# Expert tiles in groups of four, with the narrow halves of the down product on two row groups

### What does this kernel compute?

```python
# x: (8, 128, 256), 1024 tokens; 64 experts, FFN = 176, TOP_K = 6
x = x + xattn(layernorm(x), ctx, ctx, ...)
h = layernorm(x)
scores = softmax(h @ gate_w.T)
topk_w, topk_ids = top_k(scores, 6); topk_w /= sum(topk_w) + 1e-20
comb[t, topk_ids] += topk_w
gu = einsum('th,efh->tef', h, w_gate_up)        # all in float32
act = silu(gu[..., :176]) * gu[..., 176:] * comb[:, :, None]
routed = einsum('tef,ehf->th', act, w_down)
shared = (silu(h @ sg.T) * (h @ su.T)) @ ws_down.T
out = x + routed + shared
```

### What was edited?

Main tiles are worked in groups of four (the first four as two pairs): gate and up of four tiles, then the four wide down products, then the four narrow ones; ScalarE takes the four results after that. The narrow products lose their padding: odd tiles keep the 48 hidden rows and the 48 weight rows on partitions 64 to 111, even tiles on 0 to 47. The results of a group lie in two halves of two PSUM banks. Overflow tiles go in pairs on TensorE. The list of overflow tiles becomes a row by two TensorE products with the identity and a VectorE copy. The scatter-add gets a bound, so that slots without a token, whose index is N or more, are left out. The two fills of the padding with zeros are gone.

```diff
+        def narrow_weights(u):
+            return WB[UG * (u % 2):UG * (u % 2) + F2, u // 2 * D:(u // 2 + 1) * D]
+        def narrow_rows(w):
+            return AC[UG * (w % 2):UG * (w % 2) + F2, QUAD + w // 2 % 2, :]
+        def result(w):
+            return PS[:, 6 + w % 2, w // 2 % 2 * D:(w // 2 % 2 + 1) * D]
...
-                sp.dma_start(WB[0:F2, u * D:(u + 1) * D], rest).then_inc(s_w[u % GRP], 16)
+                sp.dma_start(narrow_weights(u), rest).then_inc(s_w[u % GRP], 16)
...
-            sp.wait_ge(s_wbz, 1)
...
-            sp.dma_start(lst_d, LST[:]).then_inc(s_lstd, 16)
...
-            sp.dma_start(LROW[:], lst_d.rearrange("(o t) c -> o (t c)", o=1)).then_inc(s_lrow, 16)
...
-            nc.gpsimd.memset(WB[:], 0.0).then_inc(s_wbz, 1)
...
-                                        YS[:, u % YR, :], None, compute_op=ALU.add).then_inc(s_acc[j], 16)
+                                        YS[:, u % YR, :], None, compute_op=ALU.add,
+                                        bounds_check=N - 1, oob_is_err=False).then_inc(s_acc[j], 16)
...
+            def group(i, u, n=QUAD):
+                for j in range(n):
+                    step(i, u + j)
+                for j in range(n):
+                    result_out(i, u + j)
...
-                nc.scalar.activation(YS[:, u % YR, :], PS[:, 6 + u % 2, 0:D], ACT.Copy,
+                nc.scalar.activation(YS[:, u % YR, :], result(u), ACT.Copy,
                                      scale=WT[:, u % 4:u % 4 + 1]).then_inc(s_y, 1)
...
-            v.memset(AC[:], 0.0)
...
+            def list_row():
+                dve.wait_ge(s_lturn, 1)
+                v.tensor_copy(LROW[:].rearrange("o (t c) -> o c t", c=2),
+                              PS[0:1, LIST_W % 2, 256:512].rearrange("o (c t) -> o c t", c=2)).then_inc(s_lrow, 1)
...
-                ge(dve, s_d, t + (w - 1))
-                v.tensor_tensor(AC[:, w % 2, 0, :], SG[:, w % 2, 0, :], PS[:, 4 + w % 2, 0:128], ALU.mult)
-                v.tensor_tensor(AC[0:F2, w % 2, 1, :], SG[0:F2, w % 2, 1, :], PS[UG:UG + F2, 2 + w % 2, 128:256],
+                ge(dve, s_d, t + (w - QUAD + 1))
+                v.tensor_tensor(AC[:, w % QUAD, :], SG[:, w % 2, 0, :], PS[:, 4 + w % 2, 0:128], ALU.mult)
+                v.tensor_tensor(narrow_rows(w), SG[0:F2, w % 2, 1, :], PS[UG:UG + F2, 2 + w % 2, 128:256],
                                 ALU.mult).then_inc(s_act, 1)
...
-            def step(i, u):
+            def wide(i, u, first):
+                pe.wait_ge(s_act, i * U + (u + 1))
+                mm(result(u), AC[:, u % QUAD, :], WA[:, u * WROW + KD * GUW:(u + 1) * WROW], start=first, stop=False,
+                   skip_group_check=not first)
+            def narrow(u, first):
+                return mm(result(u), narrow_rows(u), narrow_weights(u), start=False, stop=True, skip_group_check=not first)
+            def group(i, u, n=QUAD):
                 t = i * U
-                gate_up(i, u + 1)
-                rows(i, u + LOOK_R)
-                pe.wait_ge(s_act, t + (u + 1))
-                ge(pe, s_y, t + (u - 1))
-                mm(PS[:, 6 + u % 2, 0:D], AC[:, u % 2, 0, :], WA[:, u * WROW + KD * GUW:(u + 1) * WROW], start=True, stop=False)
-                mm(PS[:, 6 + u % 2, 0:D], AC[:, u % 2, 1, :], WB[:, u * D:(u + 1) * D],
-                   start=False, stop=True).then_inc(s_d, 1)
+                for j in range(n):
+                    gate_up(i, u + j + 1)
+                    rows(i, u + j + LOOK_R)
+                ge(pe, s_y, t + u)
+                for j in range(n):
+                    wide(i, u + j, j < 2)
+                for j in range(n):
+                    last = narrow(u + j, j < 2)
+                last.then_inc(s_d, n)
+            def downs(t, n):
+                pe.wait_ge(s_y, t)
+                for w in range(t, t + n):
+                    wide(w // U, w % U, True)
+                for w in range(t, t + n):
+                    last = narrow(w % U, True)
+                last.then_inc(s_d, n)
+            def late_pairs(T, t=E):
+                with pe.If(T > t):
+                    ahead(t)
+                    if t + 1 < TILES - 1:
+                        with pe.If(T > t + 1):
+                            ahead(t + 1)
+                            downs(t, 2)
...
```

More of the change, by code:

```diff
@@ L47 @@
 X_HELD = 2
+QUAD = 4
+LIST_W = 6
 SORTED = B - 2
@@ L68, in program @@
     acc = [out] + [nc.dram_tensor(f"acc_{j}", [N + 128, D], f32).ap() for j in range(1, NACC)]
-    lst_d = nc.dram_tensor("tile_list", [128, 2], i32).ap()
     with ExitStack() as ctx:
@@ L168, in program @@
         LST = sb("LST", [128, 2], i32)
+        LSF = sb("LSF", [128, 2])
         XIR = sb("XIR", [128, U], i32)
@@ L175, in program @@
         SG = sb("SG", [128, 2, 2, 128])
-        AC = sb("AC", [128, 2, 2, 128])
+        AC = sb("AC", [128, QUAD + 2, 128])
         WA = sb("WA", [128, R * WROW])
-        WB = sb("WB", [128, R * D])
+        WB = sb("WB", [128, R // 2 * D])
         SUM = [X[:, :, :].rearrange("p b d -> p (b d)"), CT[:, :, :].rearrange("p h n -> p (h n)"),
@@ L198, in program @@
             sem(n) for n in ("s_v1", "s_r1", "s_vg", "s_rg", "s_nb", "s_yn", "s_v2", "s_r2"))
-        s_cnt, s_list, s_lstd, s_lrow = sem("s_cnt"), sem("s_list"), sem("s_lstd"), sem("s_lrow")
+        s_cnt, s_list, s_lturn, s_lrow = sem("s_cnt"), sem("s_list"), sem("s_lturn"), sem("s_lrow")
         s_tsc, s_ost, s_share = sem("s_tsc"), sem("s_ost"), sem("s_share")
         s_pos = [sem(f"s_pos{p}") for p in range(TOPK)]
-        s_xi, s_xinit, s_wbz = sem("s_xi"), sem("s_xinit"), sem("s_wbz")
+        s_xi, s_xinit = sem("s_xi"), sem("s_xinit")
         s_dve = sem("s_dve")
@@ L356, in _ @@
             shared_out(KEPT - 1)
-            sp.wait_ge(s_list, 1)
-            sp.dma_start(lst_d, LST[:]).then_inc(s_lstd, 16)
             for t in range(4, XR):
                 x_first(t)
-            sp.wait_ge(s_lstd, 16)
-            sp.dma_start(LROW[:], lst_d.rearrange("(o t) c -> o (t c)", o=1)).then_inc(s_lrow, 16)
+            sp.wait_ge(s_list, 1)
             T = sp.value_load(TT[0:1, 0:1], min_val=E, max_val=TILES - 1)
             K = sp.value_load(TT[0:1, 1:2], min_val=0, max_val=TILES - 1 - E)
-            sp.wait_ge(s_lrow, 16)
             with sp.Fori(1, E // U) as i:
@@ L371, in load_late @@
                 load_next(i, u, e)
+            sp.wait_ge(s_lrow, 1)
             load_late(E // U, 0)
@@ L641, in step @@
                     x_next(i, w)
-                finish_step(i, u)
+                rows_in(t, u + LOOK_R)
+            def group(i, u, n=QUAD):
[3 more added lines that the diff above has]
+                    result_out(i, u + j)
             def x_next(i, w):
@@ L651, in late_step, with result_out @@
                 silu(i * U, u + 1)
-                finish_step(i, u)
-            def finish_step(i, u):
+                rows_in(i * U, u + LOOK_R)
+                result_out(i, u)
+            def result_out(i, u):
                 t = i * U
-                rows_in(t, u + LOOK_R)
                 act.wait_ge(s_d, t + (u + 1))
@@ L665, in _ @@
             rows_in(0, 2)
-            for u in range(U):
-                step(0, u)
+            group(0, 0, 2)
+            group(0, 2, 2)
+            for u in range(QUAD, U, QUAD):
+                group(0, u)
             with act.Fori(1, E // U - 1) as i:
[L669 to L672, removed]
+                for u in range(0, U, QUAD):
+                    group(i, u)
+            for u in range(0, U, QUAD):
+                group(E // U - 1, u)
             act.wait_ge(s_list, 1)
@@ L787, in list_tiles @@
                 v.tensor_copy(TT[:, 1:2], PRE[0:1, COLS - 1:COLS])
-                v.tensor_scalar(LST[:, 1:2], LST[:, 0:1], E - 1, None, ALU.bitwise_and).then_inc(s_list, 1)
+                link(v.tensor_scalar(LST[:, 1:2], LST[:, 0:1], E - 1, None, ALU.bitwise_and))
+                v.tensor_copy(LSF[:], LST[:]).then_inc(s_list, 1)
+            def list_row():
+                dve.wait_ge(s_lturn, 1)
+                v.tensor_copy(LROW[:].rearrange("o (t c) -> o c t", c=2),
+                              PS[0:1, LIST_W % 2, 256:512].rearrange("o (c t) -> o c t", c=2)).then_inc(s_lrow, 1)
             def overflow_rows(part):
@@ L963, in _ @@
                     need(overflow_rows((u - 2) // 2))
+                if u == LIST_W - 2:
+                    list_row()
                 if u == U - XR - 1:
-                    dve.wait_ge(s_lrow, 16)
+                    dve.wait_ge(s_lrow, 1)
                 if u >= U - XR - 1 and u < U - 1:
@@ L1055, in rows @@
                 ge(pe, s_xt2, t + (w - 1))
+                if isinstance(i, int) and t + w == LIST_W:
+                    pe.wait_ge(s_list, 1)
+                    for c in range(2):
+                        last = mm(PS[0:1, w % 2, 256 + c * 128:256 + (c + 1) * 128], LSF[:, c:c + 1], IDN, start=True, stop=True)
+                    last.then_inc(s_lturn, 1)
```

(32 more changed lines are left out.)

### What does the profiler show before the change?

The page is one execution under the profiler, slowest core; times in us unless marked ns, Lnnn a source line. Parts: engine busy times, 40 slices in busy tenths (PEclk is TensorE's granted clock), DMA queues, the critical chain, the costliest instruction groups (busy, mean ns, idle before and its releaser), DMA issues.

```text
span 305.7 us, 6600 instructions
## 1 busy us (share of the span) xinstructions
PE 263.6 (86%) x1674; PEld 228.7 (75%) x1674; DVE 150.8 (49%) x696; ACT 125.7 (41%) x374; POOL 178.4 (58%) x155
## 2 busy tenths in 40 slices
PE   7998758858388977999999999999999999999710
PEld 4595436546265657999999999999999999999600
DVE  3834896768468672444333333333333333334255
ACT  2515433232132243555454555555555555555300
POOL 9302267657625670667888676677776666677600
PEclk9999996999859997999999999999999999999975
DMA  6999999999603364899999999999999999977697
GB/s 170 401 427 427 415 353 393 394 378 391 219 22 132 119 200 84 235 337 334 357 352 345 331 333 323 332 325 323 321 324 328 333 337 332 312 135 147 91 302 242
DMA packets 50631, 89.08 MB, mean 291 GB/s; under 512 B 6577, under 2 KB 37378, under 8 KB 49570
## 3 DMA queue, kind: packets, MB, share of 16 engines
q1 hardware_dynamic: 29714, 63.75, 57.8%
q0 software_dynamic: 12816, 17.12, 26.6%
q10 hardware_dynamic: 8064, 7.80, 7.5%
HBM read 58.11 MB, written 30.54 MB: 290 GB/s over the span
## 4 chain that ended last, share of the span: by engine, by line
PE 62%; DMA 11%; DVE 10%; issue 9%; ACT 3%; another core or an unknown queue 3%; POOL 1%; SPq 0%; POOLq 0%; DVEq 0%; ACTq 0%
PE PS L1188 26%; PE PS L1200 8%; PE PS L1201 8%; DMA acc<-PT,IDR 8%; PE PS L1057 4%; PE PS L1166 3%; PE PS L1140 2%; DMA CT<-acc 2%; PE PS L1020 2%; DMA CT<-in_ctxT 2%; DVE M L888 2%; PE PS L1014 1%; PE PS L1132 1%; PE PS L1027 1%
## 5 line engine op out<-in xcount | busy, mean ns | idle before, releaser
L1188 PEld LDWEIGHTS PS<-XT,WA 128*128 128x128 f32 (+1 forms) x852 | 106.6, 188 | 7.6 <-ACT XNT L556 3.4
L1188 PE MATMUL PS<-XT,WA 128*128 128x128 f32 (+1 forms) x852 | 107.4, 276 | 3.6 <-ACT XNT L556 3.1
L492 POOL DMA_INDIRECT acc<-PT,IDR x52 | 81.0, 1558 | 34.8 <-ACT PT L660 13.4
L934 DVE TENSOR_TENSOR AC<-SG,PS 128x128 f32<-128x128 f32 x71 | 20.4, 288 | 97.9 <-ACT SG L628 65.1
L446 POOL DMA_INDIRECT x_slots<-HX,SLOT x36 | 35.2, 977 | 24.4 <-DVE SLOT L824 14.8
L660 ACT ACTIVATE PT<-PS,WT 128x256 f32<-128x256 f32 x70 | 33.2, 475 | 33.2 <-issue 17.1
L1200 PE MATMUL PS<-WA,AC 128*128 128x256 f32 x140 | 41.8, 380 | 0.0
L1201 PE MATMUL PS<-WB,AC 128*128 128x256 f32 x140 | 41.6, 379 | 0.0
L492 POOL DMA_INDIRECT out_rows<-PT,IDR x18 | 28.1, 1562 | 19.9 <-ACT PT L660 11.3
L549 ACT COPY XT<-PS 128x256 f32<-128x256 f32 x73 | 27.1, 372 | 19.2 <-PE PS L1057 10.3
L627 ACT ACTIVATE SG<-PS 128x128 f32<-128x128 f32 x71 | 19.7, 277 | 32.7 <-PE PS L1188 26.0
(11 more groups left out here) (154 smaller groups left out, 324.3 us busy)
## 6 DMA issues: line engine op xcount, KB each, us to landing
WA<-in_wa SPq DMA_DIRECT2D x71, 496.0 KB
x_slots<-WA SPq DMA_DIRECT2D x1, 8704.0 KB, 28.8
VXG<-x_slots ACTq DMA_DIRECT2D x56, 136.0 KB
WB<-in_wb SPq DMA_DIRECT2D x71, 48.0 KB
acc<-ZERO SPq DMA_DIRECT2D x2, 1152.0 KB
VXG<-x_slots SPq DMA_DIRECT2D x8, 136.0 KB
CT<-in_ctxT SPq DMA_DIRECT2D x2, 512.0 KB, 6.1
X<-in_x SPq DMA_DIRECT2D x2, 512.0 KB, 6.3
```

Of the source, the lines that this page charges most:

```text
L492: pool.indirect_dma_start(acc[j], bass.IndirectOffsetOnAxis(ap=IDR[:, u:u + 1], axis=0), YS[:, u % YR, :], None, compute_op=ALU.add).then_ ...
L934: v.tensor_tensor(AC[:, w % 2, 0, :], SG[:, w % 2, 0, :], PS[:, 4 + w % 2, 0:128], ALU.mult)
L1188: last = mm(PS[0:n, (4 if c == 2 else 2) + w % 2, c % 2 * 128:(c % 2 + 1) * 128], WA[:, base:base + n], XT[:, w % 2, k, :], start=(k == 0) ...
```

### How fast was the old version?

| what | before |
|---|---|
| median time, us | 309.33 |
| profiled execution: its own time / its span, us | 307.54 / 305.7 |
| TensorE matmul busy, us (share of the span) | 263.6 (86%) |
| TensorE weight load busy | 228.7 (75%) |
| VectorE / ScalarE / GpSimd busy | 150.8 / 125.7 / 178.4 |
| scatter-adds, line 492 | 70, about 1,560 ns each on GpSimd |
| HBM read / written, MB | 58.11 / 30.54 |
| mean granted TensorE clock | 0.947 |

### Did it help?

The edit cost 1.4% of the run time.

The changed kernel took 312.33 us (median of 18 runs) against 308.83 us for the kernel before (18 runs): 1.0139 times, 95% interval 1.0103 to 1.0176. It is slower by about 4 us; the forecast was 296.5 us. The ratio and its interval leave out slow runs, so the ratio is a little above that of the two medians. Its profiled execution took 313.68 us, with a span of 311.9 us, against 307.54 and 305.7 us before.

What follows compares the result with a forecast made beforehand. TensorE was taken to set the pace in the expert stage. From 309.3 us, less 10.3 for groups, 1 for overflow pairs and 2 at the tail, plus 0.5 of new waits, it predicted 296.5 us, range 290 to 307.

Steps and rivals of the forecast that it cites:

- 10.3 for sixteen groups: Expert stage on TensorE: sixteen groups of four tiles, each with overlapped narrow down products, give 10.3 us in all.
- 1 for the pairs of overflow tiles: Overflow tiles on TensorE: three and a half pairs with overlapped narrow products give about 1 us.
- 0.5 of new waits: Allowance of 0.5 us for new waits, set against the turned list and the dropped zeroing.
- Three slots or 0.64 us less: Narrow down products on two row groups: five slots per group of four instead of eight, saving 0.64 us.
- I count no stall: Group's end: four ScalarE results, 1.9 us, wait while TensorE has 3.1 us of gate-and-up work in hand; no stall.
- 2 us off the tail: Last scatter-add, of an overflow tile: 4.5 us instead of 6.65 with few rows left, so 2 us less.
- all on the path: Expert stage: the 10.3 us from groups and about 1 us from overflow pairs all count as time gained.
- Off the path: The turned overflow list and the dropped zeroing were taken not to affect the time, beyond 0.5 us of new waits.
- The strongest way to the other side: Rival: narrow products keep 0.43 us each, group ends stall TensorE some 0.3 us; about 313 us; slower given 0.08.

### Why was the prediction wrong?

The forecast was 309.3 us less 10.3 for sixteen groups, 1 for the pairs of overflow tiles and 2 for the last scatter-add, plus 0.5 of new waits: 296.5 us. The kernel took 312.33.

**The main cause.** Taking tiles in groups of four costs at least as much as the overlapped narrow products give. With groups and with the old padded products, so with nothing gained on TensorE, the kernel took 1.037 times the time before (about 11 us more). With the 48-row products on one row group (one strip of the array's rows) it took 1.048, and with them on two row groups, which is the change, 1.014. The overlap gave back 3.4%, 10.5 us, and grouping with its fixed costs had taken 4.8%. In the two profiled executions the 56 tiles from tile 8 to tile 63 gained 2.2 us where 9 were forecast, and from there to the end 4.1 us were lost where 3 were to be gained.

**"Three slots or 0.64 us less" for a group: the overlap was under-sized, its price left out.** The products of two row groups run side by side fully: four take 1.06 us instead of 1.92, 0.86 less. I had counted 0.64. What I did not count is that TensorE loses about 0.40 us going to 48-row products and back. With the tiles taken singly again, still with 48-row products, a tile took 2.80 us instead of 2.41 and the kernel 338.14 us. So a group without other waits takes 9.64 - 0.86 + 0.40 = 9.18 us, as the trace with eight share buffers instead of four shows in 11 of 14 groups. By the same count a pair of overflow tiles saves 0.43 and pays 0.40, and there are three pairs: my 1 us for them was nothing.

The Trainium skill, page "TensorE: Matmul & The Clock Gate", section "Part 3: Packing small matmuls — row/col tiling", says that matmuls on different row groups run concurrently; the 1.06 us against 1.92 agree. It also says that a weight load overlaps running matmuls only when its row group differs, though a sentence before it allows a load into the background weight buffer as well. The kernel before does not follow the narrower rule: with every product on the whole array, weight loads were busy 38.3 of 40 us (180 to 220 us) while matmuls were busy 40.0, and the measurement decides.

**"I count no stall": this is the step that failed.** The forecast was that ScalarE's four results, 1.9 us at a group's end, hide behind the 3.1 us of work that TensorE has in hand. I followed ScalarE, which does have that time. I did not follow the share buffers. VectorE has four of them and works in order, so it cannot make the next group's first hidden rows before ScalarE has used the oldest share, and ScalarE gets its first result only when all four tiles are done. TensorE needs those hidden rows made before its second gate-and-up, which writes to the part of PSUM that they are read from. In the changed kernel VectorE's share waited 47.5 us for ScalarE between 140 and 285 us, in 12 waits, of which TensorE feels the last tenths of a microsecond in each (the mean group took 9.49 us instead of 9.18):

```profile
DVE SHARE L949 <- ACT PT L675: 47.5, 12, 4.7
```

(waits of VectorE in the changed kernel: total us, times, longest). With padded products and eight buffers instead of four the mean group fell from 10.02 to 9.75 us; in the changed kernel the same edit moved the time from 1.0139 to 1.0067 of the kernel before, with intervals that still touch. By the group times, 9.49 less 9.18, what stretches the 14 regular groups comes to 4.3 us. With eight buffers three groups still take 9.33 to 11.70 us, and what stretches those is not shown.

**The end: "2 us off the tail" was right, "all on the path" was not, and that step failed too.** The forecast took every microsecond gained on TensorE as time gained. Leaving out empty rows did take the last scatter-add from 6.65 us to at most 5.1 (296.13 to the load at 301.25, for which SyncE is not seen to wait; the landing record in the trace gives 4.7). It did not speed the chain of scatter-adds ahead of it. From 140 to 260 us a scatter-add is recorded as landed about 7.5 us after its issue (medians of the landing records: 7.6 before, 7.5 in the changed kernel), rows left out or not, and one that waits for it on the same accumulator followed 8.1 to 8.6 us after it. Before, results came evenly, 9.64 us for each round of four accumulators. Grouped, the first result of four waits for the other three tiles, and then GpSimd issues four in a row, 1.86 us apart. So tile 57 was scattered at 268.52 instead of 260.20 us, tile 60 into the same accumulator at 277.08 instead of 268.32, the last at 296.13 instead of 288.33. ScalarE began the four results of tiles 60 to 63 at 274.54 us, which is already 6.2 us after tile 60 was scattered before, and the landing of tile 57 held tile 60 for 2 us more. From there to the last one GpSimd issues almost back to back, 19.1 us (20.0 before). Even with TensorE only 3.2 us late at tile 63 (padded products, eight buffers), the last scatter-add was 8.1 us late. With the last eight main tiles in pairs tile 60's result was there about 5 us before its accumulator was free, and no gain in time is shown. A late gather behind the queued scatter-adds also held TensorE before its last down products; timeline of the changed kernel:

```profile
290.15 0.44 PE L1089 MATMUL PS<-CST,HX 128*128 128x128 f32 x2 [2.64 <-DMA HX<-x_slots,XIR]
```

**"Off the path" for the list and the fills** was right for the time as a whole: with them in and the tiles taken singly, the 48-row products alone account for the loss to about 1 us. The 0.5 us for new waits met one wait of 0.6 us of TensorE for the turned list (at 135.39 us).

**"The strongest way to the other side"**, the rival course of about 313 us, named the stall at every group's end, 0.3 us, and was right in that half (9.49 - 9.18 = 0.31); it paired it with products that do not overlap, and they do. That its 313 us lies close to the measured 312.33 is luck.

**What stays open.** In the profiled execution the loop over the tiles began 3.2 us later than before (119.76 instead of 116.53 us). In the other kernel with tiles taken singly it began at 116.50 us, in the five other grouped kernels between 116.81 and 119.11, though TensorE's work ahead of it is the same. VectorE and ScalarE each stand for several microseconds ahead of the loop for something that the trace does not hold. I don't count it to the change; whether it belongs to grouped kernels, these few traces do not decide. The two profiled executions lie 6.1 us apart and the medians only 3.5, so the timelines overstate the loss. How the price of grouping divides in time between the regular groups and the end was read from traces, not timed apart; no run put the end right and kept the groups.

### What carries over to other kernels?

When an engine's work is reordered into groups, follow every ring that assumed one tile at a time, the small ones too: here four small share buffers held up TensorE, and bursts of results into four accumulators held up the end. A saving on the busiest engine counts only until another chain, here scatter-adds that must land one after another, sets the end. Here small products on row groups paid only in runs: measure the fixed cost of entering and leaving such a run before dividing its gain by its length.

### What did the runs show that I had not expected?

Going from whole-array float32 products to 48-row ones and back cost about 0.40 us, with one row group as with two: 0.10 us on the way in, 0.20 at the end of the run and 0.10 in the next product. At both changes the weight loads, which otherwise run ahead of the products, stand 0.33 us; timeline of the weight loads in the changed kernel:

```profile
198.18 0.73 PEld L1232 LDWEIGHTS PS<-WB,AC 48*128 48x128 f32 x8 [0.33 <-issue]
199.24 1.41 PEld L1220 LDWEIGHTS PS<-XT,WA 128*128 128x128 f32 x12 [0.33 <-issue]
```

Fewer rows in a scatter-add did not make it land sooner at about the same pace of tiles (7.5 us against 7.6): the queue's data fell from 17.12 to 14.26 MB and its packet count stayed at 12,816. With the tiles taken singly, at 2.80 us a tile, it landed after 5.4 us (median, 140 to 260 us), so here the landing time moved with the pace and not with the rows.

The granted clock of TensorE between 120 and 130 us, changed kernel (us, PE, PEld, DVE, ACT, POOL busy, clock, DMA share, GB/s):

```profile
120.00:130.00 10.00, 10.00 (x68) 8.89 (x68) 4.02 (x20) 3.64 (x13) 2.01 (x2) 0.83 0.38 107
```

TensorE had stood 2.90 us before the loop's first gate-and-up, the clock fell from 2.4 to 1.2 GHz, and the gate-and-up at 122.24 took 2.31 us instead of 1.49. The kernel before stood 3.11 us there and also ran its first gate-and-up slowly (2.93 us), but its second at full clock; its slow stretch lay earlier, with a clock of 0.83 from 110 to 120 us and 1.00 from 120 to 130. From the loop's first gate-and-up to the first down product the slow clock cost about 1.5 us before and 1.7 in the changed kernel (3.04 and 4.84 us, less 1.55 for each gate-and-up with its turn), so it does not explain the loss.
